# Issuing the quantised weights' loads earlier on GpSimd, and the row constants ahead of the last turned x

### Which function is being tuned?

```python
x = x + tanh(g_xattn[0]) * L0_xattn(layernorm(x), ctx, ctx)   # linear attention, 8 heads
x = x + tanh(g_ffn[0])   * L0_ffn(layernorm(x), ...)          # 64 experts of rank 8, top 16
x = x + tanh(g_xattn[1]) * L1_xattn(layernorm(x), ctx, ...)   # window of 16 positions
x = x + tanh(g_ffn[1])   * L1_ffn(layernorm(x), ...)          # 8-bit quantised SwiGLU

def L1_ffn(x, ...):                     # x is (128, 1024) for each batch item
    qg, sg = dynamic_quant(bf16(x), inv_gate)
    qu, su = dynamic_quant(bf16(x), inv_up)
    gate_out = (qg @ w_gate.T) * sg * s_wgate        # w_gate (512, 1024)
    up_out   = (qu @ w_up.T) * su * s_wup            # w_up   (512, 1024)
    inter = bf16(clip(silu(gate_out) * up_out, -10, 10))
    qi, si = dynamic_quant(inter, inv_inter)
    return (qi @ w_down.T) * si * s_wdown            # w_down (1024, 512)
```

### What was edited?

The three weight loads on GpSimd move from behind `rstd(0, 2)` to behind `rstd(1, 0)`. In SyncE's queue the load of the row constants moves ahead of the last turned x, so it no longer stands behind that load's waits. Nothing else changes.

```diff
             load_ctx(2)
             load_ctxT(2)
             load_ctxT(3)
+            load(row_const[:, :], rows.partition_broadcast(P), rows_in)
             load_xT(3)
-            load(row_const[:, :], rows.partition_broadcast(P), rows_in)
...
             add_chunks(6)
             add_chunks(7)
             rstd(1, 0)
+            load_weights()
             rstd(1, 1)
             rstd(2, 0)
             weights(0, 0)
             rstd(0, 2)
-            load_weights()
             weights(0, 1)
```

### What did one profiled run look like?

How to read it: one execution, slowest core, us unless ns; L and a number is a source line. 1 busy time by engine, 2 the same in 40 slices (tenths; PEclk the granted TensorE clock), 3 DMA queues, 4 the chain that set the end, 5 groups by cost and what they waited for, 6 DMA issues and landing times.

```text
span 252.5 us, 8403 instructions; the slowest of 8 cores (247.5 to 252.5 us)
## 1 busy us (share of the span) xinstructions
PE 215.4 (85%) x3757; PEld 146.0 (58%) x3757; DVE 146.8 (58%) x284; ACT 125.0 (49%) x195; POOL 79.0 (31%) x108
## 2 busy tenths in 40 slices
PE   5687899999997352999996999989999998797852
PEld 5264677644786352768844877446678764543421
DVE  0658756320586250325897324742799878597984
ACT  2133426446947000559428548387694533755430
POOL 1047420101043430020274053044350365355315
PEclk9999999999999575599999999999999999999999
DMA  6999960008309994302900000000000100110104
GB/s 136 311 290 334 310 218 1 0 3 213 121 4 136 132 160 79 86 0 62 397 4 3 5 5 3 0 0 3 3 3 6 47 5 4 47 44 0 42 0 166
DMA packets 9315, 21.35 MB, mean 85 GB/s; under 512 B 688, under 2 KB 4912, under 8 KB 8640
## 3 DMA queue, kind: packets, MB, share of 16 engines
q1 hardware_dynamic: 8848, 17.68, 22.4%
q0 software_dynamic: 432, 3.15, 8.4%
HBM read 21.87 MB, written 2.10 MB: 95 GB/s over the span
## 4 chain that ended last, share of the span: by engine, by line
PE 69%; issue 10%; DVE 9%; ACT 6%; DMA 2%; POOL 2%; SPq 0%; DVEq 0%; POOLq 0%; ACTq 0%
PE half_a L926 10%; PE half_b L980 9%; PE half_a L943 7%; PE half_b L1001 6%; PE half_b L838 5%; PE half_a L838 4%; PE half_a L980 3%; PE half_a L882 3%; PE half_b L1032 3%; PE half_b L943 3%; DMA ctx_in<-in_ctx 2%; PE half_a L1001 2%; PE half_b L926 2%; PE half_a L871 1%; PE half_a L889 1%
## 5 line engine op out<-in xcount | busy, mean ns | idle before, releaser
L1001 PE MATMUL half_b<-pT,v_exp 32*32 32x32 f32 x1536 | 17.7, 200 | 14.7 <-issue 14.7
L980 PEld LDWEIGHTS half_b<-k_pad,q_exp 64*64 64x64 f32 x768 | 23.4, 135 | 4.7 <-issue 4.7
L1001 PEld LDWEIGHTS half_b<-pT,v_exp 32*32 32x32 f32 x1536 | 15.9, 111 | 17.5 <-issue 16.7
L980 PE MATMUL half_b<-k_pad,q_exp 64*64 64x32 f32 x768 | 24.8, 220 | 0.0
L433 POOL TENSOR_TENSOR probs<-probs,p_rs 128x512 f32<-128x512 f32 x12 | 12.5, 1050 | 38.4 <-DVE p_rs L1422 38.3
L413 POOL TENSOR_SCALAR ve<-ssq 128x1 f32<-128x1 f32 x14 | 3.1, 219 | 59.7 <-ACT passed L578 59.4
L926 PE MATMUL half_a<-agk,norm_own 128*128 128x288 f32 x64 | 18.3, 441 | 0.0
L648 ACT ACTIVATE q_exp<-half_b,q_bias,q_scale 128x512 f32<-128x512 f32 x24 | 16.4, 792 | 2.9 <-PE half_b L838 2.9
L661 ACT ACTIVATE o_sb<-half_b,const 128x256 f32<-128x256 f32 x12 | 5.5, 468 | 23.3 <-PE half_b L1001 23.2
L1300 DVE TENSOR_REDUCE k_nmax<-ctx_in 128x1 f32<-128x1024 f32 x4 | 4.9, 1214 | 20.7 <-DMA ctx_in<-in_ctx 20.7
L578 ACT ACTIVATE passed<-rows_x,nm 128x1024 f32<-128x1024 f32 x14 | 16.1, 1148 | 0.4
(11 more groups left out here) (239 smaller groups left out, 486.1 us busy)
## 6 DMA issues: line engine op xcount, KB each, us to landing
row_const<-in_rows SPq DMA_DIRECT2D x1, 2304.0 KB, 11.8
ctx_in<-in_ctx SPq DMA_DIRECT2D x4, 512.0 KB, 6.7
rows_x<-in_x SPq DMA_DIRECT2D x4, 512.0 KB, 16.5
agk<-in_AwT SPq DMA_DIRECT2D x2, 1024.0 KB, 13.5
bw<-in_BwT SPq DMA_DIRECT2D x1, 2048.0 KB, 16.0
out<-rows_x SPq DMA_DIRECT2D x8, 256.0 KB, 2.2
ctxT_own<-in_ctxT SPq DMA_DIRECT2D x3, 512.0 KB, 7.7
norm_own<-in_xT SPq DMA_DIRECT2D x3, 512.0 KB, 6.3
```

Of the source, the lines that this page charges most:

```text
L980: mm = nc.tensor.matmul(ps[c, i * 2 * HD:(i + 1) * 2 * HD], q_exp[b][c, t, :], k_pad[b % 2][c, t * HD:(t + 2) * HD], start=False, stop=(i ...
L1001: mm = nc.tensor.matmul(ps[c, i * 2 * HD:(i + 1) * 2 * HD], v_exp[b][c, t, :], pT[b][c, t, :], start=True, stop=True)
```

### How fast was the old version?

| what | value |
|---|---|
| time, median of 3 (lowest to highest) | 255.52 us (255.28 to 258.35) |
| the profiled execution: its time, its span | 254.31 us, 252.5 us |
| busy of the span: TensorE, VectorE, ScalarE, GpSimd | 85%, 58%, 49%, 31% |
| the chain of waits, by engine: TensorE, "issue", VectorE, ScalarE, DMA | 69%, 10%, 9%, 6%, 2% |
| weight loads, from issue to landing: gate, up, down | 11.0, 17.9, 22.9 us |
| issue of the three weight loads | 74.72, 75.47, 76.00 us |
| context and turned-x loads issued from 56.5 us | 4 of 512 KB; DMA 86% busy, 254 GB/s in 60 to 65 us |
| DMA in 80 to 85, 85 to 90, 90 to 95, 95 to 100 us | 95%, 100%, 101%, 50% busy; 133, 149, 154, 92 GB/s |
| granted TensorE clock in the same four stretches, and 100 to 105 | 0.77, 0.55, 0.79, 0.50, 0.50 |
| same-sized matmuls (16 each): L871 at 77.93, L882 at 86.75 us | 1.99 us, 3.42 us |
| row constants: issue, landing, first reader on GpSimd | 116.7, 128.5, 128.6 us |

### What happened to the run time?

Change in run time: -5.2%.

The change made the kernel faster: 243.09 us median (241.74 to 244.65, 4 runs) against 256.23 us of the kernel before (255.28 to 258.35, 4 runs), a ratio of 0.9479 with a 95% interval of 0.9392 to 0.9565, so 13.1 us less.

A forecast was written before the change was run, and what follows sets the result against it. The prediction took TensorE to set the end where the change acts, short of instructions from 80.8 to 100.2 us. Its sum was 255.5 - 16.5 + 8 = 247 us, with 240 to 254 us as the range.

The forecast's parts named there:

- TensorE starves while the weights fly: From 80.8 to 100.2 us TensorE is short of instructions, not data, while the three weight loads fly.
- the stops are late instruction fetches: Three stretches of issue, 5.13, 2.76 and 4.64 us, read as instruction fetches that queue behind the weights' packets.
- 12.5 us of issue and 4 us of low clock: Time lost on TensorE's chain during the weight loads' flight; the change removes about 16.5 us from the chain.
- The collision, 8 us back: Moved weights meet four 512 KB loads from 56.5 us: VectorE's lands perhaps 5 us later, first scores starve some 3 us.
- strongest way to the other side: Slow weight packets hold the context until about 75 us, VectorE stalls through the scores, starvation moves there: about 259 us.
- nothing on the chain for long: Row constants come about 15 us sooner and free GpSimd's first smoothing, which feeds nothing on the chain for long.

### Why was the prediction right in its direction and its range, and where it was wrong?

The main cause of the measured outcome: in the kernel before, the three weight loads flew from 74.7 to 98.9 us, over the windowed attention of the first item, and TensorE, which does hundreds of tiny matmuls there (82 of them in 1.22 us), stopped three times for want of instructions: each of these stops ended 1.0 to 1.6 us after a packet of instructions had landed. These stops show as "issue", time in which the engine waits for nothing else that the profile shows. That was 11.0 us on the median core and 1.1 us after the change. With the weight loads moved alone, the kernel took 0.9536 of the time before (12.0 of 258.65 us less); with the row constants moved alone it took 0.9897.

**That TensorE starves while the weights fly: right.** Moving only the loads brings these stops from 11.0 to 1.7 us on the median core. Putting the load of the gate weights alone back to its old time gives 4.5 us of them; putting back three copies of half the bytes, without the cast to bf16, gives 5.4 us from GpSimd's queue and 5.1 us from SyncE's. It takes busy DMA engines over a dense stretch of small matmuls, not a certain queue and not the cast.

**That the stops are late instruction fetches: right, as far as the traces go.** In the kernel before, the queue of instructions, q8, shows a packet in each of the microseconds 74, 83, 91, 97 and 101; TensorE went on at 85.90, 93.63 and 100.20 us. The second of them, in the view of the DMA queues from 83 to 84 us:

```profile
q0 software_dynamic: 27, 0.14, 125.0%
q8 instruction: 1, 0.02, 8.0%
```

In the kernel after, the packets come in the microseconds 75, 80, 83, 86 and 91. On the eight cores of the kernel before each of the 24 stops ended 1.0 to 1.6 us after such a packet had landed. So did all 126 stops of over 0.8 us that the chains of all cores show between 76 and 150 us in the traces of the eight kernels (0.9 to 1.6 us), the short one that the kernel after keeps among them. The packets themselves took 0.9 to 1.7 us in this stretch before and 0.9 to 1.4 us after: they are hardly slower, they start late. Between the last two stops TensorE ran 128 matmuls with their 128 weight loads and stopped again. The Trainium skill, "Runtime: NRT & Kernel Launch", section "Instruction fetch mechanics", says that instructions are refilled in blocks of 16 KiB, which are 256 instructions; this agrees with the trace's 128 and 128 between two stops. The same section of the Trainium skill calls the cost of crossing a block mostly hidden; the 11 us here say that it isn't under such a load, and the measurement decides. When a fetch was asked for is not in the trace, so where it was held up before its packet started stays open.

**The size, 12.5 us of issue and 4 us of low clock: right for one core, too high for the typical one.** Both were read from core 0, which had the most. The median core had 11.0 us of issue and kept 1.1, so 9.9 us went. For the clock, take the four groups of matmuls right behind the stops (L882, L926, L889 and the next L926). On core 0 they took 3.42, 2.22, 1.71 and 1.72 us at the low clock and 2.06, 1.17, 0.87 and 0.97 us after, 4.0 us less; the medians of the eight cores are 8.45 and 5.07 us in sum, 3.4 us less.

**The collision, 8 us back: wrong, and this is the step that failed.** The prediction had the moved weight loads still flying when VectorE wants the context of item 2, which would land 5 us late, and had the first scores starve for 3 us. For this it put the loads behind the operation at 46.70 us, at about 47 us. But the operation at 46.70 us is the last of `rstd(1, 1)`; `rstd(1, 0)` has the same three lines and ended 12 us sooner, at 34.7 us. The loads were in fact issued at 36.3 us and the last landed at 61.1, when the context loads had only just begun. VectorE read the context at 64.76 us before and at 67.31 after, of which 1.6 us is this core's later start, and the last 1 us cost nothing: VectorE began to read the first scores as soon as TensorE had made them, at 67.61 and 69.19 us. No core had a stop over 0.3 us between 60 and 76 us. So the term is 0 in place of 8. Without it the sum reads 239 us.

**The price of that collision was also too low.** With the loads really put behind `rstd(1, 1)`, issued at 47.07 us, the context landed after 19.2 us, VectorE began 12.1 us late where 5 were forecast, and the ratio was 0.9895: the gain was all but gone. The prediction's strongest way to the other side had VectorE stall until about 75 us and the starvation move there, for about 259 us. For the place that the prediction had wrongly read, its stall was right; the scores did not starve, and what came on top was a granted clock of 0.50 from 75 to 90 us on core 0. For the real place it was no danger.

**The row constants, "nothing on the chain for long": wrong in a small way.** They were priced at nothing; moved alone they gave 1 to 4 us. The chain shows no gain from GpSimd smoothing sooner; one stop of TensorE of 1.9 to 2.1 us goes, in the attention of item 1. Before, the 2.3 MB flew from 116.7 to 128.5 us, over the score matmuls of item 1; afterwards they fly over long matmuls. The stop comes 7 us after the landing, but it follows the flight: on all 16 cores of the two kernels in which the flight ran 12.0 to 14.5 us into those score matmuls it is there, and on the 48 cores of the other six, with at most 4.3 us, it came once. The instruction packets fit: over those score matmuls and the next long ones core 0 got them in the microseconds 117, 125 and 135 before, and in 102, 107, 112 and 122 after. That is one packet fewer before, and TensorE stopped at 135.88 us, just as the next was on its way.

**From 239 to 243.** An estimate for the median core is 9.9 (issue) + 3.4 (clock) + 1.9 (second stop), 15.2 us; its scores began 0.6 us later, and it gained 14.9 us (251.6 to 236.7). In the attention TensorE now also waits 1.15 us for VectorE. The metric gained only 13.1. In the profiled execution after, the slowest core stood 6.1 us above the median core (1.8 to 4.5 us in the other three), and in the one before 1.0 us. How much of this belongs to the change stays open. So the 247 us were near 243 partly by luck: a term of 8 us that was not there hid that the gain on the chain had been read from the core with the most, and the sum without it, 239 us, lies outside the stated range.

### What carries over to other kernels?

Look for "issue" time of TensorE that lies within the flight of a large transfer: place such transfers over stretches with few, long instructions, not where hundreds of tiny matmuls run, whichever queue carries them. A prefetch has two edges, though: issued 11 us later it met urgent loads and lost 11 us, so write down where the flight ends and what other load is wanted then. Where one helper is called many times, count its calls before taking a row as the one that the diff names.

### What did the runs show of the hardware that was not expected?

- TensorE stopped for 2.8 to 5.1 us at a time, with 256 matmuls and weight loads between two of the stops, with 16 DMA engines kept busy by only 133 to 154 GB/s of cast loads; copies without the cast from either queue did the same, with 5.1 and 5.4 us of stops for flights of 14.1 and 12.5 us in place of 11.0 us for 22.9.
- Each of the 126 stops over 0.8 us in eight traces ended 0.9 to 1.6 us after a packet of the instruction queue had landed, and those of the kernel before took 0.9 to 1.7 us between 72 and 103 us: they started late.
- TensorE held less than two blocks of 256 in reserve. Its last packet before the first stop landed at 75.3 us on core 0 of the kernel before, and to the stop at 80.76 us it ran 232 matmuls and 231 weight loads.
- The score matmuls, 133 with 131 weight loads in 5 us, ran without a stop while the DMA engines were 103% busy; the attention's, 128 with their loads in 1.93 us, did not.
- A context load of 512 KB in SyncE's queue landed after 19.2 us in place of 7.3 us while GpSimd's cast loads were in flight.
- After the stops the granted clock stood at 0.50, the lower level of 1.2 GHz, in 95 to 105 us of the kernel before, and at 0.84 in 105 to 110 us. The four L926 matmuls at 101.27 us took 2.22 us, and 1.17 us at a granted clock of 1.00 in the kernel after.
